# The first layer's pass as one sequence of 32 equal chunks, with its start made ready beside the statistics

## The chip, the cores and the metric

One core of a Trainium2 chip. It has five engines with their own instruction queues: TensorE (PE in the profile), VectorE (DVE), ScalarE (ACT), GpSimd (POOL) and SyncE (SP, here only the issuer of transfers). They meet through semaphores. The time is the device time of one execution in microseconds (us), the median of three.

## What is computed

Two layers on an input x of 2 images, 384 channels, 128 by 128 pixels, fp32. The change concerns the first half of the first layer:

```python
qkv = einsum('bchw,oc->bohw', gn(x), w_qkv)     # 384 -> 1152 channels; gn: group norm, 32 groups per image
qkv = dwconv3x3(qkv, w_dw)                      # 3x3 per channel, zero rows and columns at the border
q, k, v = split(qkv)
q, k = l2norm(q), l2norm(k)                     # over all pixels of an image
attn = einsum('bhcn,bhdn->bhcd', q, k) * temperature
out = sum(a_i * topk_softmax(attn, k_i) @ v)    # four k_i
x = x + einsum('bchw,oc->bohw', out, w_proj)
x = x + layer1(gn(x))                           # 1x1, 8x8 FFT filter, 3x3, gelu gate, 1x1
```

## The kernel before

The work of the first layer is done in three blocks of instructions, each closed by a barrier of all engines.

**Statistics.** `norm_coefficients` (L116) gives the chain of small steps that turns the VectorE statistics into a scale and a shift per channel: VectorE aggregates (`aggregate`, L141), TensorE averages over groups, ScalarE takes one square root, and VectorE does the rest (the last is L165). Ahead of it SyncE loads x in 16 pieces of 3 MB (`st_x`, two buffers, L238), and VectorE takes `bn_stats` of each (L250). The chain runs once, for both images, after the last piece.

**The pass.** It goes over 8 rows of x at a time (a chunk, 1024 columns per channel tile; 1152 output channels are QT = 9 tiles of 128). For each chunk TensorE multiplies the normalised x by `w_qkv` in three fp32r products (high by high, low by high, high by low, 9 matmuls of 512 columns for half a tile, 18 halves j = 0 to 17), and ScalarE copies each half tile into the window `u` (10 rows of 130 columns per tile, 2 rows carried over from the chunk before by a transfer `u<-u`). From this window come the 3x3 taps. Six tiles (q and k, `TURNED`) are done on VectorE: ScalarE writes the centre tap into PSUM, VectorE adds the 8 others (`add_tap`, L773), the last into `y`; TensorE turns `y`, ScalarE copies it to `qkT` and takes its squares, and TensorE multiplies the q and k parts (gram), which VectorE adds up once per chunk (`add_gram`, L755). Two tiles (v) have their products made by ScalarE and added by GpSimd (`pool_y`, L707); the last tile (`LEAD`) is split between TensorE and GpSimd. v goes to DRAM (`v_scratch`). VectorE runs two taps (`EARLY`) ahead of the tile that it finishes. The order on each engine is written out by hand by j (`CENTRE_AT`, `TURN_AT`, `PRODUCT_AT` and so on).

Since an output row needs the row below it, chunk 0 of an image gives 7 rows, chunks 1 to 15 give 8, and a tail (c = C = 16) gives the last row. `rows_of_chunk` (L356) says which. So an image is 17 steps, and between the images the queues run empty: after chunk 15, GpSimd clears the row below (`clear_below`, L710), the six tiles of the tail go one after the other through ScalarE, VectorE, TensorE and ScalarE, the rows above are cleared (L733), and chunk 0 of the next image begins as the first one did. The pass begins by loading and splitting the weights (L738 to L742, VectorE), clearing `u` (L684, GpSimd) and loading, normalising and splitting chunk 0; TensorE waits for all of it (L454).

**The rest.** The attention weights, then v and x are read back 32 times (1.5 MB each) and the first layer's result is written; then the second layer.

## Time and profile before

| | |
|---|---|
| median of 3 runs | 3969.13 us (3967.85 to 3970.5) |
| the profiled execution | 3966.09 us, of which its span 3964.2 us |
| statistics and coefficients | 0 to 168.5 us |
| start of the pass to VectorE's first tap | 168.5 to 212.7 us |
| image 0's chunks 0 to 15, VectorE | 212.7 to 1210.9 us |
| tail, and start of image 1 | 1210.9 to 1258.5 us |
| image 1's chunks 0 to 15, VectorE | 1258.5 to 2251.5 us |
| tail, to the end of the block | 2251.5 to 2284.6 us |
| mean granted TensorE clock | 0.971 of full |

The span is from the first to the last instruction. A row of the trace in order of time gives the start, the time in us, the engine and line, the operation, output and input with their shapes, how many instructions it merges, and in brackets how long the engine had been idle before it and what ended that.

### The profile page before, as it was taken

Reading aid. Unit: us, or ns where it says so; the run is one execution under the profiler, and the core shown is the slowest. Engines: PE = TensorE matmul, PEld = TensorE weight load, DVE = VectorE, ACT = ScalarE, POOL = GpSimd, SP = SyncE. Lnnn points to the kernel's source line nnn. Section 1 sums busy time; section 2 is a strip of 40 time slices with the busy share of each in tenths; the row PEclk is TensorE's granted clock in tenths of the full one; section 3 lists DMA queues with packets and bytes.
Section 4 is the critical chain, followed back from the end, with each engine's and each line's share of the span. In section 5 each row is a group of like instructions: output and inputs, shape, how many; then the busy total and the mean of one; then the engine's idle time right before and its main releaser. Section 6 shows DMA issues by size and latency. Waiting matters only on the chain. (4 is left out here: it accounts for less than half of the span.)

```text
span 3964.2 us, 58128 instructions
## 1 busy us (share of the span) xinstructions
PE 3457.3 (87%) x18310; PEld 2772.3 (70%) x18310; DVE 3380.0 (85%) x3463; ACT 2802.0 (71%) x3995; POOL 2949.4 (74%) x1330
## 2 busy tenths in 40 slices
PE   0099999999996999999999669999899998999997
PEld 0087877878775878787788558888667765766664
DVE  6689999999996999999999866664888887788878
ACT  0078898888885988888889722224777776777774
POOL 0179898998985999989899745554777776777775
PEclk9999999999997999999999779999999999999998
DMA  7521212212121122121221169996133233332332
GB/s 319 226 78 62 72 68 71 78 63 71 69 71 38 63 78 72 67 72 62 73 69 60 40 235 382 382 382 256 62 144 143 111 127 114 126 143 112 126 127 100
DMA packets 195092, 496.80 MB, mean 125 GB/s; under 512 B 13013, under 2 KB 90213, under 8 KB 188645
## 3 DMA queue, kind: packets, MB, share of 16 engines
q1 hardware_dynamic: 182116, 444.48, 30.4%
q10 hardware_dynamic: 12800, 50.33, 3.2%
q8 instruction: 67, 1.10, 0.1%
q14 instruction: 109, 0.88, 0.1%
HBM read 305.64 MB, written 151.39 MB: 115 GB/s over the span
## 5 line engine op out<-in xcount | busy, mean ns | idle before, releaser
L773 DVE SCALAR_TENSOR_TENSOR banks<-u,taps,banks 128x1024 f32<-128x1024 f32 (+2 forms) x1428 | 1693.7, 1223 | 69.9 <-ACT banks L576 49.7
L707 POOL TENSOR_TENSOR pool_y<-pool_y,product 128x1024 f32<-128x1024 f32 (+1 forms) x544 | 1279.3, 2352 | 191.8 <-ACT product L576 111.3
L1580 POOL TENSOR_TENSOR p_x<-p_x,f_product 128x1024 f32<-128x1024 f32 (+1 forms) x272 | 616.3, 2266 | 188.9 <-ACT f_product L1492 162.4
L462 PE MATMUL banks<-x_high,wq_high 128*128 128x512 f32 x1728 | 726.5, 420 | 29.9 <-POOL x_low L690 29.9
L576 ACT ACTIVATE product<-u,taps 128x1024 f32<-128x1024 f32 (+1 forms) x680 | 747.1, 1126 | 5.4 <-POOL pool_y L707 3.9
L462 PE MATMUL banks<-x_high,wq_low 128*128 128x512 f32 x1728 | 684.2, 396 | 0.0
L462 PE MATMUL banks<-x_low,wq_high 128*128 128x512 f32 x1728 | 684.0, 396 | 0.0
L1633 DVE SCALAR_TENSOR_TENSOR banks<-f_u,taps,banks 128x1024 f32<-128x1024 f32 (+1 forms) x510 | 626.8, 1229 | 8.9 <-ACT banks L1492 1.2
L564 ACT COPY u<-banks 128x512 f32<-128x512 f32 x576 | 347.8, 604 | 181.8 <-PE banks L462 181.8
L462 PEld LDWEIGHTS banks<-x_high,wq_high 128*128 128x128 f32 x1728 | 327.9, 190 | 87.5 <-issue 29.9
L462 PEld LDWEIGHTS banks<-x_low,wq_high 128*128 128x128 f32 x1728 | 325.8, 189 | 79.8
L1112 POOL TENSOR_TENSOR low<-loaded,high 128x1024 fp32r<-128x1024 f32 x96 | 228.8, 2413 | 191.0 <-ACT high L1051 191.0
L462 PEld LDWEIGHTS banks<-x_high,wq_low 128*128 128x128 f32 x1728 | 328.2, 190 | 57.2
L478 PEld LDWEIGHTS banks<-u,lead_diag 128*128 128x128 f32 x2580 | 322.1, 191 | 57.7 <-ACT lead_y L626 23.4
L478 PE MATMUL banks<-u,lead_diag 128*128 128x128 f32 x2580 | 334.6, 276 | 17.5 <-ACT lead_y L626 9.5
L1568 POOL TENSOR_TENSOR low<-loaded,high 128x1024 fp32r<-128x1024 f32 x93 | 232.0, 2494 | 153.0 <-ACT high L1466 153.0
L490 PE MATMUL banks<-identity,y 128*128 128x128 f32 x1536 | 246.2, 283 | 112.7 <-DVE y L773 66.6
L1400 PE MATMUL banks<-wi_high,high 128*128 128x384 f32 x768 | 337.4, 439 | 4.6 <-POOL p_x L1563 3.5
L707 POOL TENSOR_TENSOR lead_y<-lead_y,product 128x1024 f32<-128x1024 f32 (+1 forms) x136 | 311.7, 2292 | 20.1 <-POOL pool_y L707 2.1
L1622 DVE TENSOR_TENSOR spectra<-banks,filt_sb 128x384 f32<-128x384 f32 x256 | 141.5, 553 | 199.5 <-PE banks L1415 196.1
L1492 ACT ACTIVATE f_product<-f_u,taps 128x1024 f32<-128x1024 f32 (+1 forms) x272 | 296.1, 1106 | 0.1
L1051 ACT CAST high<-loaded 128x1024 fp32r<-128x1024 f32 x96 | 94.4, 1047 | 284.2 <-DVE p_x L1206 236.2
(178 smaller groups left out, 6856.1 us busy)
## 6 DMA issues: line engine op xcount, KB each, us to landing
st_x<-in_x SPq DMA_DIRECT2D x16, 3072.0 KB, 10.1
a_x<-in_x SPq DMA_DIRECT2D x32, 1536.0 KB, 7.0
loaded<-v_scratch SPq DMA_DIRECT2D x32, 1536.0 KB, 9.6
p_x<-in_x SPq DMA_DIRECT2D x32, 1536.0 KB, 12.8
x_scratch<-p_x ACTq DMA_DIRECT2D x32, 1536.0 KB, 12.7
loaded<-x_scratch SPq DMA_DIRECT2D x32, 1536.0 KB, 9.6
p_x<-x_scratch SPq DMA_DIRECT2D x30, 1536.0 KB, 6.7
out<-p_x SPq DMA_DIRECT2D x30, 1536.0 KB, 5.7
```

The costliest lines, as they stand in the source:

```text
L462: last = nc.tensor.matmul(up[h], w[:, k, t * P:(t + 1) * P], xp[:, s, k, h * HALF:(h + 1) * HALF], start=(k == 0 and i == 0), stop=(k == T ...
L478: last = nc.tensor.matmul(lead_ps, lead_diag[:, tap, :], u[:, LEAD, r + tap // 3, tap % 3:tap % 3 + W], start=(tap == LEAD_TAPS[0]), stop= ...
L490: last = nc.tensor.transpose(turned[:, at * P:(at + 1) * P], y[:, d % 2, r * W:(r + 1) * W], identity[:])
L564: nc.scalar.copy(u[:, t, 2 + h * R // 2:2 + (h + 1) * R // 2, 1:1 + W], rows).then_inc(u_written, 1)
L576: return nc.scalar.activation(image(to, r0, r1), shifted(t, tap, r0, r1), ACT.Copy, scale=taps[:, t, tap:tap + 1])
L707: nc.gpsimd.tensor_tensor(to, to, product[:, ADDED.index((e, i)) % PRODUCTS, 0:r1 * W], ALU.add).then_inc(pooled, 1)
L773: nc.vector.scalar_tensor_tensor(image(to, r0, r1), shifted(t, tap, r0, r1), taps[:, t, tap:tap + 1], image(acc[d % 2], r0, r1), ALU.mult, ...
L1400: last = nc.tensor.matmul(s1_ps[j % 2], xp[:, odd, t, j * P:(j + 1) * P], w[:, t, :], start=(t == 0 and i == 0), stop=(t == T - 1 and i == 2))
L1492: return nc.scalar.activation(rows_of(to, rows), shifted(t, s, tap, rows), ACT.Copy, scale=taps[:, t, tap:tap + 1])
L1568: nc.gpsimd.tensor_tensor(in_blocks(x_low[:, s, t, :]), blocked(loaded[:, s, t, :]), in_blocks(x_high[:, s, t, :]).bitcast(F32), ALU.subtr ...
L1580: nc.gpsimd.tensor_tensor(to, to, product[:, i % PRODUCTS, 0:height(c) * W], ALU.add).then_inc(pooled, 1)
L1633: nc.vector.scalar_tensor_tensor(rows_of(to, rows), shifted(t, s, tap, rows), taps[:, t, tap:tap + 1], rows_of(acc, rows), ALU.mult, ALU.a ...
```

## The change

The images become one sequence of 32 chunks. Row 0 of both images is projected once, ahead of the sequence: TensorE multiplies the two rows together (9 tiles, 9 matmuls of 256 columns each), ScalarE puts image 0's into the window and image 1's into `opening`, which goes to DRAM (`first_rows`) with a row of zeros above it. Chunk c then takes rows 8c + 1 to 8c + 8 of x and gives rows 8c to 8c + 7; the last chunk of an image loads 7 rows, and its eighth is zero. At the end of image 0 the carry reads the two rows above image 1 from `first_rows` instead of from the window. There is no tail.

The weights, their split, 5 diagonal matrices instead of 9, the first rows and the first chunk are loaded, normalised and split in the statistics' block, on ScalarE's queue, ScalarE and GpSimd. The coefficients are worked out once per image: image 0's on VectorE after piece 1 of image 1 (the tenth of 16), image 1's after the last piece. `u` is cleared only at its two edge columns and first row. The first half of the diff, and the core of the second:

```diff
+    v_d = nc.dram_tensor("v_scratch", [B, T, P, H * W], F32).ap()
+    first_d = nc.dram_tensor("first_rows", [QT, P, 2 * W], F32).ap()
     x1_d = nc.dram_tensor("x1_scratch", [B, P, T, H * W], F32).ap()
...
+        w_high, w_low = early("wq_high", [P, T, 3 * CH], F32R), early("wq_low", [P, T, 3 * CH], F32R)
+        taps = early("taps0", [P, QT, 9])
+        lead_diag = early("lead_diag", [P, len(LEAD_TAPS), P])
+        chunk_x = early("a_x", [P, T, CW])
+        x_high, x_low = early("x_high", [P, 2, T, CW], F32R), early("x_low", [P, 2, T, CW], F32R)
+        junk = early("junk", [P, CW])
+        rows = junk[:, 0:T * B * W].rearrange("p (t n) -> p t n", t=T)
+        rows_high, rows_low = x_high[:, 1, :, 0:B * W], x_low[:, 1, :, 0:B * W]
+        x_loaded, rows_loaded = early_sem("a_x_loaded"), early_sem("a_rows_loaded")
+        normalised, rows_normalised = early_sem("a_normalised"), early_sem("a_rows_normalised")
+        high_ready, rows_cast = early_sem("a_high"), early_sem("a_rows_cast")
+        xn_ready, rows_split = early_sem("a_xn"), early_sem("a_rows_split")
         with ExitStack() as ctx:
             def sb(name, shape):
@@ -213,11 +239,12 @@
             PIECES = C // 2
             xs = sb("st_x", [P, 2, T, 2 * CW])
             partials = sb("st_partials", [P, B, C * T * 12])
...
-            vector, tensor, scalar = norm_coefficients(nc, ctx, "gn0", partials, group_avg,
-                                                       banks[:, 0, :], gn0)
+            steps = [norm_coefficients(nc, ctx, f"gn0{b}", partials, group_avg, banks[:, b, :], gn0, b, 1) for b in range(B)]
...
+                        if isinstance(c, int) and (b, c) == (1, 1):
+                            dve.wait_ge(st_used, PIECES)
+                            for step in steps[0][0]:
+                                step(dve)
+                            dve.sem_inc(coefs_known, 1)
...
                 dve.wait_ge(st_used, B * PIECES)
-                for step in vector:
+                for step in steps[1][0]:
                     step(dve)
+                dve.sem_inc(coefs_known, 1)
...
-                for step in tensor:
-                    step(pe)
+                for _, tensor, _ in steps:
+                    for step in tensor:
+                        step(pe)
...
-                scalar(act)
+                act.dma_start(wq_raw[:], wqkv.rearrange("(p t) o -> p t o", t=T)).then_inc(weights_loaded, 16)
+                act.dma_start(taps[:], wdw0.rearrange("(t p) k -> p t k", p=P)).then_inc(weights_loaded, 16)
+                for b in range(B):
+                    act.dma_start(rows[:, :, b * W:(b + 1) * W], xv[b][:, :, 0:W]).then_inc(rows_loaded, 16)
+                act.dma_start(chunk_x[:], xv[0][:, :, W:W + CW]).then_inc(x_loaded, 16)
+                def normalise(ap, b):
+                    return nc.scalar.activation(ap, ap, ACT.Identity, bias=gn0[:, b, 2:3], scale=gn0[:, b, 1:2])
+                act.wait_ge(weights_loaded, 32)
+                nc.scalar.copy(w_high[:], wq_raw[:]).then_inc(split, 1)
+                act.wait_ge(consts_loaded, 16 * 8)
+                for i, tap in enumerate(LEAD_TAPS):
+                    nc.scalar.activation(lead_diag[:, i, :], identity[:], ACT.Copy, scale=taps[:, LEAD, tap:tap + 1])
+                steps[0][2](act)
+                act.wait_ge(coefs_known, 1)
+                act.wait_ge(x_loaded, 16)
+                normalise(chunk_x[:], 0).then_inc(normalised, 1)
+                act.wait_ge(normalised, 1)
+                for k in range(T):
+                    nc.scalar.copy(x_high[:, 0, k], chunk_x[:, k]).then_inc(high_ready, 1)
+                steps[1][2](act)
+                act.wait_ge(rows_loaded, 16 * B)
+                for b in range(B):
+                    act.wait_ge(coefs_known, b + 1)
+                    normalise(rows[:, :, b * W:(b + 1) * W], b).then_inc(rows_normalised, 1)
+                    act.wait_ge(rows_normalised, b + 1)
+                    nc.scalar.copy(rows_high[:, :, b * W:(b + 1) * W], rows[:, :, b * W:(b + 1) * W]).then_inc(rows_cast, 1)
+            @block.gpsimd
+            def _(pool):
+                pool.wait_ge(split, 1)
+                nc.gpsimd.tensor_tensor(w_low[:], wq_raw[:], w_high[:].bitcast(F32), ALU.subtract).then_inc(split, 1)
+                for k in range(T):
+                    pool.wait_ge(high_ready, k + 1)
+                    nc.gpsimd.tensor_tensor(x_low[:, 0, k], chunk_x[:, k], x_high[:, 0, k].bitcast(F32),
+                                            ALU.subtract).then_inc(xn_ready, 1)
+                for b in range(B):
+                    own = slice(b * W, (b + 1) * W)
+                    pool.wait_ge(rows_cast, b + 1)
+                    nc.gpsimd.tensor_tensor(rows_low[:, :, own], rows[:, :, own], rows_high[:, :, own].bitcast(F32),
+                                            ALU.subtract).then_inc(rows_split, 1)
...
+            LAST = (R - 1) * W
+            CLEARED = 5
...
+            def over_images(engine, body):
+                for b in range(B):
+                    for c in (0, 1):
+                        body(b, c, c % 2)
+                    with engine.Fori(1, C // 2 - 2) as pair:
+                        for s in (0, 1):
+                            body(b, 2 * pair + s, s)
+                    for c in range(C - 4, C):
+                        body(b, c, c % 2)
...
+            def before(b, c):
+                if not (isinstance(c, int) and c == 0):
+                    return b, c - 1
+                return (b - 1, C - 1) if b else None
...
                 def load(b, c):
+                    n = LAST if last_chunk(c) else CW
                     after(sp, xn_ready, (b * C + c) * T)
                     end_waits(sp, passed)
-                    sp.dma_start(xs[:], xv[b][:, :, bass.ds(c * CW, CW)]).then_inc(x_loaded, 16)
-                load(0, 0)
+                    sp.dma_start(chunk_x[:, :, 0:n], xv[b][:, :, bass.ds(c * CW + W, n)]).then_inc(x_loaded, 16)
                 load(0, 1)
...
+                sp.wait_ge(cleared, CLEARED)
+                sp.wait_ge(rows_kept, QT)
+                end_waits(sp, passed)
+                sp.dma_start(first_d.rearrange("q p n -> p q n"), opening.rearrange("p q r w -> p q (r w)")
+                             ).then_inc(rows_stored, 16)
+                def carry(b, c, t):
+                    if not following(b, c):
+                        return
+                    if last_chunk(c):
+                        sp.wait_ge(rows_stored, 16)
+                    end_waits(sp, passed)
+                    source = first_d[t].rearrange("p (r w) -> p r w", r=2) if last_chunk(c) else u[:, t, R:UR, 1:1 + W]
+                    sp.dma_start(u[:, t, 0:2, 1:1 + W], source).then_inc(carried[t], 16)
+                def store(b, c, i, source):
+                    end_waits(sp, passed)
+                    sp.dma_start(v_d[b, i][:, bass.ds(c * CW, CW)], source).then_inc(v_stored[i], 16)
...
+                over_images(sp, chunk)
+                finish_pooled(B - 1, C - 1, 1)
...
+                passes = ((w_high, x_high, rows_high), (w_low, x_high, rows_high), (w_high, x_low, rows_low))
+                pe.wait_ge(rows_split, B)
+                for i, t in enumerate(ORDER):
+                    after(pe, rows_kept, i - 1)
+                    for k in range(T):
+                        for j, (w, _, xp) in enumerate(passes):
+                            last = nc.tensor.matmul(up[i % 2][:, 0:B * W], w[:, k, t * P:(t + 1) * P], xp[:, k, :],
+                                                    start=(k == 0 and j == 0), stop=(k == T - 1 and j == 2))
+                    last.then_inc(rows_ready, 1)
+                pe.wait_ge(rows_kept, QT)
...
-                    pe.wait_ge(gram_added, b * NC + C)
-                    convolve_lead(C, 0)
-                    for d in range(KT):
-                        turn(C, d, 0)
-                    for p in range(PAIRS):
-                        multiply_gram(C, p, (b + 1) * NC * R)
...
+                for i, t in enumerate(ORDER):
+                    act.wait_ge(rows_ready, i + 1)
+                    nc.scalar.copy(u[:, t, 1, 1:1 + W], up[i % 2][:, 0:W])
+                    nc.scalar.copy(opening[:, t, 1, :], up[i % 2][:, W:2 * W]).then_inc(rows_kept, 1)
+                act.wait_ge(cleared, CLEARED)
...
-                nc.gpsimd.memset(u[:], 0.0).then_inc(cleared, 1)
...
+                for edge in (0, UW - 1):
+                    nc.gpsimd.memset(u[:].rearrange("p q r w -> p (q r) w")[:, :, edge:edge + 1], 0.0).then_inc(cleared, 1)
+                nc.gpsimd.memset(u[:, :, 0, 1:1 + W], 0.0).then_inc(cleared, 1)
+                nc.gpsimd.memset(opening[:, :, 0, :], 0.0).then_inc(cleared, 1)
                 nc.gpsimd.memset(gram[:], 0.0).then_inc(cleared, 1)
...
                 def normalise(b, c):
+                    n = LAST if last_chunk(c) else CW
                     dve.wait_ge(x_loaded, (b * C + c + 1) * 16)
-                    nc.vector.tensor_scalar(xs[:], xs[:], gn0[:, b, 0:1], gn0[:, b, 1:2],
+                    if last_chunk(c):
+                        nc.vector.memset(chunk_x[:, :, n:], 0.0)
+                    nc.vector.tensor_scalar(chunk_x[:, :, 0:n], chunk_x[:, :, 0:n], gn0[:, b, 0:1], gn0[:, b, 1:2],
                                             ALU.subtract, ALU.mult).then_inc(normalised, 1)
```

## Rows read from the trace of the kernel before

**Rows 1.** Busy time by stretch (the first line names the columns).

```profile
core 0: us, PE busy (x) PEld busy (x) DVE busy (x) ACT busy (x) POOL busy (x), PEclk, DMA share, GB/s
20.00:158.60 138.60, 0.00 (x0) 0.00 (x0) 115.33 (x192) 0.00 (x0) 0.00 (x0) 1.00 0.84 335
168.50:212.70 44.20, 16.42 (x78) 13.86 (x79) 13.15 (x13) 8.24 (x13) 21.56 (x6) 1.00 0.33 113
272.00:1160.00 888.00, 843.37 (x5062) 712.14 (x5061) 877.54 (x713) 787.63 (x1158) 807.30 (x330) 0.99 0.20 70
1211.00:1258.50 47.50, 27.06 (x142) 22.41 (x143) 15.33 (x48) 20.16 (x60) 18.03 (x37) 0.71 0.06 21
2338.00:2733.00 395.00, 392.19 (x1716) 321.53 (x1714) 247.56 (x302) 96.70 (x98) 225.49 (x95) 1.00 0.95 363
```

**Rows 2.** VectorE in order of time, statistics: start us, us, instructions [idle before].

```profile
108.19 7.22 DVE L250 BATCH_NORM_STATS2 st_partials<-st_x 128x512 f32 x12 [2.52 <-DMA st_x<-in_x]
...
158.64 5.54 DVE L141 BATCH_NORM_AGGREGATE gn_own<-st_partials 128x2 f32<-128x576 f32 x2
...
168.29 0.17 DVE L165 TENSOR_SCALAR gn<-gn_var 128x2 f32<-128x2 f32 x1
```

**Rows 3.** VectorE in order of time, from the weights to the pass's first taps.

```profile
176.66 3.95 DVE L738 CAST wq_high<-qkT 128x3456 fp32r<-128x3456 f32 x1 [8.20 <-DMA taps<-in_wdw]
...
212.75 7.11 DVE L773 SCALAR_TENSOR_TENSOR banks<-u,taps,banks 128x896 f32<-128x896 f32 x6 [8.08 <-ACT banks L576]
```

**Rows 4.** TensorE in order of time, the pass's first matmuls.

```profile
196.28 0.77 PE L462 MATMUL banks<-x_high,wq_high 128*128 128x512 f32 x1 [29.85 <-POOL x_low L690]
...
200.63 0.39 PE L462 MATMUL banks<-x_high,wq_low 128*128 128x512 f32 x1
...
204.36 0.39 PE L462 MATMUL banks<-x_low,wq_high 128*128 128x512 f32 x1
...
204.59 1.28 PE L478 MATMUL banks<-u,lead_diag 128*128 128x128 f32 x10
```

**Rows 5.** VectorE groups by shape, of 200 to 272 and 272 to 1160 us.

```profile
L773 DVE SCALAR_TENSOR_TENSOR banks<-u,taps,banks 128x896 f32<-128x896 f32 x42 | 47.3, 1153 | 11.0 <-ACT banks L576 10.2
...
L773 DVE SCALAR_TENSOR_TENSOR banks<-u,taps,banks 128x1024 f32<-128x1024 f32 x599 | 747.5, 1286 | 10.4 <-ACT banks L576 2.3
```

**Rows 6.** VectorE in order of time, from image 0's last chunk on.

```profile
1207.95 1.81 DVE L773 SCALAR_TENSOR_TENSOR banks<-u,taps,banks 128x128 f32<-128x128 f32 x3 [2.93 <-ACT banks L576]
...
1209.66 1.28 DVE L773 SCALAR_TENSOR_TENSOR y<-u,taps,banks 128x1024 f32<-128x1024 f32 x1
...
1258.52 7.11 DVE L773 SCALAR_TENSOR_TENSOR banks<-u,taps,banks 128x896 f32<-128x896 f32 x6 [14.63 <-ACT banks L576]
...
1266.98 3.27 DVE L773 SCALAR_TENSOR_TENSOR banks<-u,taps,banks 128x896 f32<-128x896 f32 x3 [1.36 <-ACT banks L576]
```

**Rows 7.** VectorE, then GpSimd, in order of time, end of the pass.

```profile
2250.17 1.28 DVE L773 SCALAR_TENSOR_TENSOR y<-u,taps,banks 128x1024 f32<-128x1024 f32 x1
...
2259.84 0.55 DVE L755 TENSOR_TENSOR gram<-gram,banks 96x384 f32<-96x384 f32 x1 [8.39 <-PE banks L505]
...
2284.07 0.55 DVE L755 TENSOR_TENSOR gram<-gram,banks 96x384 f32<-96x384 f32 x1 [1.97 <-PE banks L505]
...
2235.25 19.84 POOL L707 TENSOR_TENSOR pool_y<-pool_y,product 128x1024 f32<-128x1024 f32 x8 [1.73 <-issue]
```

**Rows 8.** Transfers by kind: count, KB, median us to landing.

```profile
st_x<-in_x SPq DMA_DIRECT2D x16, 3072.0 KB, 10.1
...
a_x<-in_x SPq DMA_DIRECT2D x32, 1536.0 KB, 7.0
...
loaded<-v_scratch SPq DMA_DIRECT2D x32, 1536.0 KB, 9.6
...
loaded<-x_scratch SPq DMA_DIRECT2D x32, 1536.0 KB, 9.6
...
v_scratch<-pool_y SPq DMA_DIRECT2D x64, 512.0 KB, 2.7
```

More of the change, by code:

```diff
@@ L379, in nth_added @@
             def nth_added(b, c, e, i):
[L380 to L384 removed]
+                return (b * C + c) * len(ADDED) + ADDED.index((e, i))
             @block.sync
             def _(sp):
[L388 to L389 removed]
@@ new lines, in _, with project @@
+                pe.wait_ge(rows_kept, QT)
+                def project(b, c, s, j):
+                    m = (b * C + c) * STEPS + j
+                    t, h = ORDER[j // 2], j % 2
+                    after(pe, u_written, m - 1)
+                    for k in range(T):
+                        for i, (w, xp, _) in enumerate(passes):
+                            last = nc.tensor.matmul(up[h], w[:, k, t * P:(t + 1) * P], xp[:, s, k, h * HALF:(h + 1) * HALF],
+                                                    start=(k == 0 and i == 0), stop=(k == T - 1 and i == 2))
+                    last.then_inc(up_ready, 1)
@@ new lines, in convolve_lead @@
+                def convolve_lead(b, c, r):
+                    g = b * C + c
+                    if r == 0:
+                        pe.wait_ge(u_written, g * STEPS + 2)
+                    after(pe, lead_kept, g * R + r)
+                    if r == 0:
+                        after(pe, gram_added, g - 1)
+                    for i, tap in enumerate(LEAD_TAPS):
+                        last = nc.tensor.matmul(lead_ps, lead_diag[:, i, :], u[:, LEAD, r + tap // 3, tap % 3:tap % 3 + W],
+                                                start=(i == 0), stop=(i == len(LEAD_TAPS) - 1))
+                    last.then_inc(lead_ready, 1)
@@ L540, in _ @@
+                over_images(pe, chunk)
+                end = B - 1, C - 1
+                turn(*end, 2, 1)
+                for i in range(len(PIECES)):
+                    turn(*end, 3, i)
+                multiply_gram(*end, 1, B * C * R)
+                for d in (4, 5):
+                    for i in range(len(PIECES)):
+                        turn(*end, d, i)
+                multiply_gram(*end, 2, B * C * R)
+                multiply_gram(*end, 3, B * C * R)
             @block.scalar
@@ new lines, in _ @@
+                over_images(act, chunk)
+                end = B - 1, C - 1
+                pool_centre(*end, 1)
+                keep_turned(*end, 2, 1)
+                centre(*end, 5)
+                for d in (3, 4, 5):
+                    for i in range(4) if d == 3 else range(4, 8) if d == 4 else ():
+                        pool_product(*end, 1, i)
+                    for i in range(len(PIECES)):
+                        keep_turned(*end, d, i)
+                        if i == 0:
+                            square(*end, d)
@@ new lines, in convolve @@
+                def convolve(b, c, some):
+                    g = b * C + c
+                    for e, i in some:
+                        n = nth_added(b, c, e, i)
+                        if i == 0 and e == LEAD:
+                            pool.wait_ge(lead_kept, (g + 1) * R)
+                        elif i == 0:
+                            pool.wait_ge(pool_centred, g * 2 + e + 1)
+                        pool.wait_ge(products, n + 1)
+                        after(pool, pooled, n)
+                        to = lead_y[:] if e == LEAD else pool_y[:, e]
+                        nc.gpsimd.tensor_tensor(to, to, product[:, ADDED.index((e, i)) % PRODUCTS], ALU.add).then_inc(pooled, 1)
@@ L772, in add_tap @@
                         to, done = y[:, d % 2], y_ready
-                    nc.vector.scalar_tensor_tensor(image(to, r0, r1), shifted(t, tap, r0, r1), taps[:, t, tap:tap + 1],
-                                                   image(acc[d % 2], r0, r1), ALU.mult, ALU.add).then_inc(done, 1)
-                dve.wait_ge(cleared, 2)
-                normalise(0, 0)
+                    nc.vector.scalar_tensor_tensor(image(to), shifted(t, tap), taps[:, t, tap:tap + 1], image(acc[d % 2]),
+                                                   ALU.mult, ALU.add).then_inc(done, 1)
@@ L778, in _ @@
+                dve.wait_ge(cleared, CLEARED)
                 normalise(0, 1)
[L779 to L800 removed]
@@ L805, in late @@
+                over_images(dve, tiles)
+                add_gram(B - 1, C - 1)
+        begin.close()
         def late(name, shape, dtype=F32):
```

541 lines of the change are left out of this document (194 added, 347 removed).

## The prediction

> **What bounds the kernel now.** I read the busy times by stretch first [rows 1]. While the statistics run, VectorE is busy 115.3 of 138.6 us and the transfers move 335 GB/s at a share of 0.84: each piece of 3 MB lands 10.1 us after its issue [rows 8], there are two buffers, and `bn_stats` of a piece takes 7.2 us [rows 2], so the loop is set by the transfers, with some room on the queues. In the steady part of the pass (272 to 1160 us) VectorE is busy 877.5 of 888 us, GpSimd 807, ScalarE 788, and TensorE runs at full clock: VectorE's chain of taps sets the pace and nothing else comes close to making it wait. Two stretches have no bound at all: the 44.2 us from the coefficients to the first tap (VectorE busy 13) and the 47.5 us between the images (VectorE busy 15, mostly with taps of 128 columns). The order in time shows their ends: the last full tap of image 0 starts at 1209.66, the first of image 1 at 1258.52 [rows 6]; at the end of the pass the last full tap starts at 2250.17 and the block's last instruction at 2284.07 [rows 7]. After that comes a stretch bound by transfers (share 0.95), which the change touches only through the place of v in DRAM.
>
> **Part 1, the statistics get longer.** Two things are added. ScalarE's queue moves the weights (1728 KB), taps (40), first rows (384) and chunk 0 (1536), 3.8 MB in all, beside `st_x`. At the 335 GB/s of this stretch [rows 1] they cost 11.3 us if nothing hides them; hidden in the 16% that the queues are idle, and in the first microseconds, when SyncE is still issuing small constants, they cost nothing. The trace shows no two queues side by side at this place. I take 4 us, bounds 0 and 11.3: the transfers start first and meet the fewest pieces, but the pieces behind wait for a landing, not for bytes. The Trainium skill speaks against the cover (DMA: Bandwidth & Descriptors, Issuing engines are not separate DMA queues): transfers started from different engines end up on the same 16 DMA engines and interleave, so a second queue saves only issue time. By it the sum would take the full 11.3 us and the forecast be 7.3 us later; no run here has shown it yet.
>
> The second: image 0's coefficients now stand in VectorE's queue after the tenth piece. The chain of both images took from 158.64 to 168.46 us, 9.8 us, of which two aggregations 5.54 [rows 2]; for one image it is 9.8 - 2.8 = 7.05 us. Behind it waits the eleventh piece's `bn_stats`, for whose data VectorE was idle 2.52 us anyway [rows 2], so 4.5 us are left, and since each load waits for a buffer that `bn_stats` frees, they are not won back. Bounds 0 (if the loads catch up) and 7.05. The last piece then ends at 158.6 + 4 + 4.5 = 167.1. Image 1's chain, 7.05 us, ends at 174.1 instead of 168.5.
>
> **Part 2, from there to the first tap.** Behind the coefficients comes image 1's first row: normalise and cast on ScalarE, low part on GpSimd, each 384 columns. GpSimd takes 19.84 / 8 = 2.48 us for an add of 1024 columns [rows 7], so 0.9 us for 384; ScalarE's two steps I put at 0.6 each, below GpSimd's, and 0.8 for the barrier and the hand-overs: 2.9 us, 177.0. Image 0's row, and chunk 0 with its 3072 columns, are done earlier, under the statistics; if that cover went, they would stand here. Then the 81 matmuls of 256 columns. The trace has 512 columns at a pitch of 0.233 us at the full 2.4 GHz ((204.36 - 200.63) / 16), 0.435 us at the lower clock that the first ten run at after a long idle ((200.63 - 196.28) / 10), and ten of 128 columns in 1.28 us, 0.128 each or less [rows 4]. Between 0.117 (half of 0.233) and 0.128 I take 0.124: 81 give 10.0 us, the clock adds 2 (it rose 4.3 us after the first matmul, and half of that work is lost), and ScalarE's last copies and the hand-over 0.7, an estimate: 12.7 us, TensorE starts chunk 0 at 189.7. Beside it, GpSimd clears 4 strips instead of the window and SyncE loads chunk 1 from the block's first moment (7.0 us [rows 8]), neither on the path. From the first matmul to the first tap it was 212.75 - 196.28 = 16.5 us [rows 3, 4], of which 10 x 0.20 = 2.0 for the clock, which is now up: 14.5, so the first tap is at 204.2. What is removed from this place: loading and splitting the weights (to VectorE's cast at 176.66, 8.2 us of waiting [rows 3]), chunk 0's normalising and splitting, `u`'s full clearing. Gain: 212.75 - 204.2 = 8.5 us. With the bounds of part 1 it is -1.4 to 17.
>
> **Part 3, first tap to last full tap.** Before, 2250.17 + 1.28 - 212.75 = 2038.7 us. Removed: the time between the images, from 1210.94 to 1258.52 [rows 6], 47.6 us; the wait for the tail's centre tap, 2.93 us [rows 6], once per image, 5.9; the tail's two early taps of 128 columns, 1.81 - 1.28 = 0.53, twice, 1.1. Added: chunk 0 has 8 rows instead of 7; a tap of 1024 columns takes 1286 ns and one of 896 columns 1153 ns [rows 5], 48 taps of 0.133 us in each image: 12.8. VectorE's wait of 1.36 us in image 1's first chunk [rows 6] goes, since the pipeline is full, and 1 us of the like in image 0's, since a longer tile hides it: 2.4. The first rows from DRAM replace a carry of 2 rows; both are transfers of 128 KB that are needed one chunk later, so they cost nothing; the clearing of one row ahead of a normalise is a fraction of a microsecond. Sum: -47.6 - 5.9 - 1.1 + 12.8 - 2.4 = -44.2 us. It rests on image 1's chunk 0 being paced like any other chunk: on each queue it has the work of a steady chunk in the same order.
>
> **Part 4, the end.** Last full tap to the block's end was 2284.62 - 2251.45 = 33.2 us. Without the tail it is the path to the gram of chunk 15: 2260.39 - 2251.45 = 8.9 us. GpSimd may take over: its last 8 adds ended at 2255.09 [rows 7], 1.7 us of idle before them was for the cleared rows, and a store of 512 KB takes 2.7 us to land [rows 8]; with the issue about 9 us after the last tap, which itself comes 3.5 us sooner. I take 9.3. Gain 23.9 us.
>
> **Sum.** 8.5 + 44.2 + 23.9 = 76.6 us. The profiled execution, 3966.1 us (span 3964.2 and 1.9 around it), becomes 3889.5; the median of the runs lies 3.0 us above it, so 3892.5.
>
> **Rivals.** (a) *The start gives nothing back.* The 3.8 MB are paid in full, 11.3 instead of 4 us, and the whole chain of image 0, 7.05 instead of 4.5. For it: the share of 0.84 leaves 22 us of the queues' time in 138, but not as gaps that a piece under way could spare; against it: the extra load ends within the first third. Time: 3892.5 + 9.9 = 3902. The page's rule above leads to this one. (b) *The boundary isn't smooth.* GpSimd (91% busy) or ScalarE (89%) is behind at the end of image 0, or the rows from DRAM come late, and VectorE waits for half a tile each time: for it, VectorE's margin over GpSimd is 8% of a chunk of 62 us, 5 us; against it, the work per chunk doesn't change. Price 5 to 15 us, time 3898 to 3908. (c) *Less is added than I think*: the transfers hide wholly, the loads catch up; 8.5 us less, 3884. (d) *The other side: v in DRAM.* The stride of v's rows between partitions shrinks from 68 to 64 KB. The stretch that reads v back is bound by transfers, 395 us at a share of 0.95 [rows 1], and v is a third of its bytes, some 130 us. Were reads at a stride of 64 KB much slower, the gain could be eaten; it decides from 76.6 / 130, 59% slower. Against it: x in DRAM has the same 64 KB between channels, and `x_scratch` (192 KB between partitions) lands in the same 9.6 us as v does now [rows 8]. With 80% slower reads the time is 3997. (e) *The change doesn't do what it says*, the chunks of image 1 start late all the same because a wait runs across the boundary: without the 44.2 us of part 3, 3937.
>
> **Chances.** My forecast, 3885 to 3899: 0.50. (a) 0.20. (b) 0.10. (c) 0.14. (d) 0.02. (e) 0.04. A change of 0.2% is 8 us, about what a measurement of this kernel can tell from none. Faster by more than that in (a), (b), (c), (e) and the forecast: 0.97; slower 0.02, the same 0.01. The range takes in (a) to (c) with their bounds: 3875 to 3909.
>
> **What would show it.** In the profile of the changed kernel: the last `bn_stats` ends near 167 us (a: 174; c: 159); the matmuls of 256 columns start near 177 and last 12 us; the first tap of 1024 columns stands near 204; VectorE has no wait over 3 us between the images, and the first to the last full tap takes 1994 us; the last `add_gram` or the block's end stands near 2207; the stretch that reads v back takes as long as before. It would be wrong if the `bn_stats` loop grew by more than 16 us in all, or if VectorE stood idle for ScalarE's centre taps after chunk 15 of image 0.

## The result and the profile after

The changed kernel takes 3899.7 us (median of 4 runs, 3896.94 to 3900.09) against 3969.82 us before (4 runs): ratio 0.9823, 95% interval 0.9811 to 0.9835, 70 us faster. The prediction said 3892.5, range 3875 to 3909. The profiled execution took 3896.9 us, its span 3895.1.

The busy times by stretch, for the statistics, the pass and the read-back (columns as in [rows 1]):

```profile
core 0: us, PE busy (x) PEld busy (x) DVE busy (x) ACT busy (x) POOL busy (x), PEclk, DMA share, GB/s
28.50:107.40 78.90, 0.00 (x0) 0.00 (x0) 64.97 (x108) 0.00 (x0) 0.00 (x0) 1.00 0.88 349
209.00:2205.40 1996.40, 1878.04 (x11211) 1583.97 (x11210) 1974.33 (x1599) 1758.65 (x2577) 1785.15 (x732) 0.98 0.19 67
2268.20:2663.20 395.00, 392.74 (x1718) 321.98 (x1716) 245.26 (x302) 96.71 (x98) 226.08 (x95) 1.00 0.96 363
```

In the pass VectorE is busy 1974 of 1996 us, with no stretch left out at the boundary. In the read-back TensorE is busy 392.7 of 395 us, as it was before (392.2, [rows 1]); that stretch is no longer and no shorter.

VectorE in order of time, statistics:

```profile
28.55 7.22 DVE L277 BATCH_NORM_STATS2 st_partials<-st_x 128x6 f32<-128x512 f32 x12 [28.55 <-DMA st_x<-in_x]
...
107.45 7.22 DVE L277 BATCH_NORM_STATS2 st_partials<-st_x 128x6 f32<-128x512 f32 x12 [0.64 <-DMA st_x<-in_x]
114.59 2.74 DVE L141 BATCH_NORM_AGGREGATE gn_own<-st_partials 128x2 f32<-128x576 f32 x1
...
122.00 14.34 DVE L277 BATCH_NORM_STATS2 st_partials<-st_x 128x512 f32 x24 [0.47 <-DVE gn L165]
...
165.25 7.22 DVE L277 BATCH_NORM_STATS2 st_partials<-st_x 128x6 f32<-128x512 f32 x12 [0.98 <-DMA st_x<-in_x]
...
179.25 0.15 DVE L165 TENSOR_SCALAR gn<-gn_var 128x1 f32<-128x1 f32 x1
```

The first piece is 8.7 us later than the 19.84 us at which VectorE began before, the tenth 9.0 later than its 98.45. The transfers of the first microseconds show where the 8.7 come from; the kernel before, then this one (columns as above):

```profile
2.50:10.50 8.00, 0.00 (x0) 0.00 (x0) 0.00 (x0) 0.00 (x0) 0.00 (x0) 1.00 0.07 4
10.50:20.00 9.50, 0.00 (x0) 0.00 (x0) 0.16 (x1) 0.00 (x0) 0.00 (x0) 1.00 0.97 406
```

```profile
7.50:13.50 6.00, 0.00 (x0) 0.00 (x0) 0.00 (x0) 1.28 (x1) 0.00 (x0) 1.00 0.22 20
15.00:28.50 13.50, 0.00 (x0) 0.00 (x0) 0.00 (x0) 5.83 (x7) 7.46 (x1) 1.00 1.01 413
```

While the small constants, and in this kernel the taps, are on their way, the queues move next to nothing in both kernels (4 and 20 GB/s). Here the weights have gone ahead of that pause instead of filling it, and it ends 3 to 4 us later. After it both queues together move 413 GB/s, at which the first rows and chunk 0 (2.0 MB) take 4.8 us. Then image 0's coefficients stand in the queue (114.59 to 121.53), and the eleventh piece starts at 122.00 where it started at 108.19 [rows 2]: 13.8 us late, and the last ends 13.9 us late (172.47 against 158.61). TensorE, from the first rows to chunk 0, and VectorE's first taps:

```profile
182.16 0.55 PE L536 MATMUL banks<-x_high,wq_high 128*128 128x256 f32 x1 [4.72 <-PEq L232]
...
186.14 0.32 PE L536 MATMUL banks<-x_high,wq_high 128*128 128x256 f32 x1
...
193.62 0.28 PE L536 MATMUL banks<-x_low,wq_high 128*128 128x256 f32 x1
194.42 0.50 PE L547 MATMUL banks<-x_high,wq_high 128*128 128x512 f32 x1 [0.52 <-ACT product L618]
```

```profile
209.09 7.92 DVE L801 SCALAR_TENSOR_TENSOR banks<-u,taps,banks 128x1024 f32<-128x1024 f32 x6 [18.16 <-ACT banks L641]
```

The 81 matmuls of 256 columns take 11.7 us with the last one's tail: 0.221 us each for the first 18 ((186.14 - 182.16) / 18), then (193.62 - 186.14) / 62 = 0.121. The first tap comes 3.7 us sooner than before (209.09 against 212.75, [rows 3]). At the boundary, VectorE goes from image 0's last full tap (the first row) into image 1's chunk 0 without a wait (no time in brackets):

```profile
1201.94 1.28 DVE L801 SCALAR_TENSOR_TENSOR y<-u,taps,banks 128x1024 f32<-128x1024 f32 x1
1203.13 8.83 DVE L801 SCALAR_TENSOR_TENSOR banks<-u,taps,banks 128x1024 f32<-128x1024 f32 x7
```

and the end of the pass is that of a chunk; GpSimd's 8 adds (the row after it) end at 2210.11, and the last gram at 2214.79, 9.4 us after the last full tap, where the block's last instruction stood 33.2 us after it [rows 7]:

```profile
2204.10 1.28 DVE L801 SCALAR_TENSOR_TENSOR y<-u,taps,banks 128x1024 f32<-128x1024 f32 x1
2214.24 0.55 DVE L784 TENSOR_TENSOR gram<-gram,banks 96x384 f32<-96x384 f32 x1 [8.86 <-PE banks L583]
```

```profile
2190.25 19.86 POOL L757 TENSOR_TENSOR pool_y<-pool_y,product 128x1024 f32<-128x1024 f32 x8 [0.17 <-POOL pool_y L757]
```

Transfers by kind, the ones that changed:

```profile
loaded<-v_scratch SPq DMA_DIRECT2D x32, 1536.0 KB, 11.9
p_x<-in_x SPq DMA_DIRECT2D x32, 1536.0 KB, 14.8
...
a_x<-in_x ACTq DMA_DIRECT2D x1, 1536.0 KB, 26.7
...
junk<-in_x ACTq DMA_DIRECT2D x2, 192.0 KB, 15.0
...
taps<-in_wdw ACTq DMA_DIRECT2D x1, 40.5 KB, 15.3
```

Chunk 0's load takes 26.7 us to land beside `st_x` where a lone one takes 7.0 [rows 8], and the 192 KB of an image's first row take 15.0. v's and x's loads land later than the 9.6 and 12.8 us they took before.

### The profile page after: what moved, and what is told of

Same layout as the page of the kernel before. It is cut to its first block and busy times, and to the rows that moved or that the text cites. A ratio compares the mean times of both kernels' runs of the same rounds, so it can differ in the third digit from the quotient of the medians.

```text
span 3895.1 us, 57128 instructions
## 1 busy us (share of the span) xinstructions
PE 3460.1 (89%) x18375; PEld 2779.2 (71%) x18375; DVE 3353.9 (86%) x3368; ACT 2795.9 (72%) x3932; POOL 2926.2 (75%) x1269
## 5 line engine op out<-in xcount | busy, mean ns | idle before, releaser
L801 DVE SCALAR_TENSOR_TENSOR banks<-u,taps,banks 128x1024 f32<-128x1024 f32 x1344 | 1676.5, 1286 | 39.9 <-ACT banks L641 21.5
L757 POOL TENSOR_TENSOR pool_y<-pool_y,product 128x1024 f32<-128x1024 f32 x512 | 1265.4, 2472 | 185.4 <-ACT product L641 123.8
L641 ACT ACTIVATE product<-u,taps 128x1024 f32<-128x1024 f32 x640 | 734.3, 1175 | 1.6 <-POOL pool_y L757 1.6
L757 POOL TENSOR_TENSOR lead_y<-lead_y,product 128x1024 f32<-128x1024 f32 x128 | 308.4, 2409 | 18.7 <-POOL pool_y L757 2.0
L1441 PEld LDWEIGHTS banks<-inverse,spectra 128*128 128x128 f32 x1536 | 208.4, 192 | 120.1 <-issue 51.7
```

What stands on the lines that cost most here:

```text
L641: return nc.scalar.activation(image(to), shifted(t, tap), ACT.Copy, scale=taps[:, t, tap:tap + 1])
L757: nc.gpsimd.tensor_tensor(to, to, product[:, ADDED.index((e, i)) % PRODUCTS], ALU.add).then_inc(pooled, 1)
L801: nc.vector.scalar_tensor_tensor(image(to), shifted(t, tap), taps[:, t, tap:tap + 1], image(acc[d % 2]), ALU.mult, ALU.add).then_inc(done, 1)
L1441: last = nc.tensor.matmul(inv_ps[:, t * P:(t + 1) * P], spectra[:, j % 2, t * P:(t + 1) * P], inverse[:], start=True, stop=True)
```

## The experiments

Each starts from the changed kernel. Medians of the same kernel differ by a microsecond or two (the changed one was run again as the eighth: 3899.04), so small effects are read from the profile's stage times. Those vary too. The statistics' code of the changed kernel stands unaltered in four traces (the changed kernel, 5, 6 and 8): the tenth piece starts there between 107.45 and 109.18 us, the last between 165.25 and 167.00, and the first tap comes between 209.09 and 210.69. The changed kernel's own trace is the earliest of the four each time. A difference in a stage of under 2 us is therefore not told from none.

**1. ScalarE's transfers start after four pieces.**

```diff
+                act.wait_ge(st_used, 4)
                 act.dma_start(wq_raw[:], wqkv.rearrange("(p t) o -> p t o", t=T)).then_inc(weights_loaded, 16)
```

> The changed kernel with one wait more: ScalarE's five transfers start when four pieces of the statistics are used, not at once. In the changed kernel the first bn_stats starts at 28.55 us (before: 19.84), the tenth piece's at 107.45 (98.45): 9.0 us for 3.8 MB. Theory A (the bytes are paid wherever they go, since the loop waits for landings and both queues share the engines): the first bn_stats is back near 20 us, but the tenth starts at 107 to 110, the time stays within 2 us of the changed kernel's. Theory B (it is the start that is dear: the small transfers and the first pieces stand behind the weights; later the idle 16% of the queues take the bytes): the tenth starts at 99 to 103 and the kernel gets 4 to 8 us faster.

```profile
19.71 7.22 DVE L277 BATCH_NORM_STATS2 st_partials<-st_x 128x6 f32<-128x512 f32 x12 [19.71 <-DMA st_x<-in_x]
...
106.84 7.22 DVE L277 BATCH_NORM_STATS2 st_partials<-st_x 128x6 f32<-128x512 f32 x12 [2.79 <-DMA st_x<-in_x]
...
164.44 7.22 DVE L277 BATCH_NORM_STATS2 st_partials<-st_x 128x6 f32<-128x512 f32 x12 [0.74 <-DMA st_x<-in_x]
```

3895.65 us, ratio to before 0.9809 (0.9792 to 0.9825), which overlaps the changed kernel's. The first piece is back at 19.71, but the tenth starts at 106.84, against 107.45 and 108.00 in the changed kernel's two traces, and 8.4 us later than before the change: the delay has moved, not gone. Theory A, for the delay. The time misses its range: the median is 3.4 to 4.1 us below the changed kernel's where I expected 2 at most. The stage times don't explain that (the first tap is 0.3 us sooner than in the one trace, 1.5 than in the other), and the profiled execution was the slowest of this kernel's four, 3897.3 us; it stays open.

**2. The cover taken away: the transfers start after the last piece.**

```diff
+                steps[0][2](act)
+                act.wait_ge(st_used, B * PIECES)
                 act.dma_start(wq_raw[:], wqkv.rearrange("(p t) o -> p t o", t=T)).then_inc(weights_loaded, 16)
...
                 act.dma_start(chunk_x[:], xv[0][:, :, W:W + CW]).then_inc(x_loaded, 16)
+                steps[1][2](act)
...
-                steps[0][2](act)
                 act.wait_ge(coefs_known, 1)
...
-                steps[1][2](act)
                 act.wait_ge(rows_loaded, 16 * B)
```

> The cover taken away: ScalarE's five transfers start after the last bn_stats. The same instructions follow. If the early transfers cost 9 us and hide what they prepare, the last bn_stats ends at 163.5 us (172.5 in the changed kernel; image 0's coefficients, 4.8 us, stay), then come the transfers (10 us or more), ScalarE's cast (3), GpSimd's low part of the weights (7.5) and of chunk 0 (7), so the pass starts at 195 instead of 182 and the kernel is 12 to 16 us slower than the changed one. If the preparation is hidden anyway elsewhere (the rival), it is no slower, or 5 us faster.

VectorE, then GpSimd's work on the weights and chunk 0:

```profile
99.20 7.22 DVE L277 BATCH_NORM_STATS2 st_partials<-st_x 128x6 f32<-128x512 f32 x12 [0.81 <-DMA st_x<-in_x]
...
113.75 14.34 DVE L277 BATCH_NORM_STATS2 st_partials<-st_x 128x512 f32 x24 [0.47 <-DVE gn L165]
...
157.19 7.22 DVE L277 BATCH_NORM_STATS2 st_partials<-st_x 128x6 f32<-128x512 f32 x12 [0.89 <-DMA st_x<-in_x]
...
218.86 7.92 DVE L802 SCALAR_TENSOR_TENSOR banks<-u,taps,banks 128x1024 f32<-128x1024 f32 x6 [18.18 <-ACT banks L642]
```

```profile
175.39 7.48 POOL L335 TENSOR_TENSOR wq_low<-wq_raw,wq_high 128x3456 fp32r<-128x3456 f32 x1 [174.93 <-ACT wq_high L315]
182.82 6.95 POOL L338 TENSOR_TENSOR x_low<-a_x,x_high 128x1024 fp32r<-128x1024 f32 x3
```

3905.82 us, 6 to 7 slower than the changed kernel. With no early transfers the tenth piece starts at 99.20 (98.45 before) and the last piece ends at 164.41, 8.1 us sooner than in the changed kernel (8.8 than in its second trace): that is what the 3.8 MB cost. At 413 GB/s they take 9.1 us. Only image 0's coefficients remain: the eleventh piece starts 5.6 us late, of which 0.75 was there already, so 4.8. The preparation then lies open, GpSimd's low parts at its end, and the first tap comes at 218.86, 9.8 us later than in the changed kernel (8.6 than in its second trace) and 6.1 later than before the change. So the cover is worth 17 to 18 us and costs 8 to 9. Of the expected 12 to 16 us, 6 to 7 came by the medians, 9.6 between the profiled executions: the weights land first, and ScalarE's cast of them starts while chunk 0 is still on its way, where I had put all transfers ahead of it (GpSimd's first row starts at 175.39; by my sum it would have been 176.5).

**3. Image 0's coefficients, a step after each of four pieces.**

```diff
-                        if isinstance(c, int) and (b, c) == (1, 1):
-                            dve.wait_ge(st_used, PIECES)
-                            for step in steps[0][0]:
-                                step(dve)
-                            dve.sem_inc(coefs_known, 1)
-                    over_chunks(dve, PIECES, stats)
+                        if b == 1 and isinstance(c, int) and c < 4:
+                            if c == 0:
+                                dve.wait_ge(st_used, PIECES)
+                            steps[0][0][c](dve)
+                            if c == 3:
+                                dve.sem_inc(coefs_known, 1)
+                    if b == 0:
+                        over_chunks(dve, PIECES, stats)
+                    else:
+                        for c in range(PIECES):
+                            stats(c, c % 2)
```

> Image 0's coefficients not in one stretch after piece 1 of image 1, but one of the four steps after each of pieces 0 to 3, so TensorE's and ScalarE's answers come while bn_stats runs. The stretch delays the eleventh piece by 4.8 us in the changed kernel and the delay stays. Theory A (VectorE's stall is what delays the loads): the last bn_stats ends 3 to 4.5 us sooner, near 168 to 169.5, the kernel 3 to 4 us faster. Theory B (what stands between pieces is the transfers' own lateness): it ends at 172 as before.

```profile
107.45 2.74 DVE L141 BATCH_NORM_AGGREGATE gn_own<-st_partials 128x2 f32<-128x576 f32 x1
110.33 7.22 DVE L277 BATCH_NORM_STATS2 st_partials<-st_x 128x6 f32<-128x512 f32 x12
...
118.33 7.22 DVE L277 BATCH_NORM_STATS2 st_partials<-st_x 128x6 f32<-128x512 f32 x12
...
163.56 7.22 DVE L277 BATCH_NORM_STATS2 st_partials<-st_x 128x6 f32<-128x512 f32 x12 [2.43 <-DMA st_x<-in_x]
```

3894.9 us, ratio 0.9809 (0.9793 to 0.9825), 4.1 us under the changed kernel run again. The last piece starts at 163.56, where it starts at 165.25 to 167.00 with the coefficients in one stretch: 1.7 to 3.4 us won where 3 to 4.5 were expected. The round trips to TensorE and ScalarE are gone, but the aggregation (2.74 us at 107.45) stands ahead of a piece that had landed by then (no idle before 110.33), and that delay stays. Theory A's direction, at the low edge of its size or under it; against the changed kernel's own trace alone the 1.7 us would not be told from none.

**4. A dose: one more chunk on ScalarE's queue.**

```diff
+            extra = sb("st_extra", [P, T, CW])
+            extra_loaded = sem("st_extra_loaded")
...
+                act.dma_start(extra[:], xv[1][:, :, W:W + CW]).then_inc(extra_loaded, 16)
...
                 steps[1][2](act)
+                act.wait_ge(extra_loaded, 16)
```

> A dose: ScalarE's queue loads one more chunk of x (1536 KB) into a tile that nothing uses. 3.8 MB delayed the tenth piece by 9.0 us, 2.4 us per MB. Theory A (bytes): 1.57 MB more add 3.5 to 4.7 us (4.7 at 335 GB/s), the last bn_stats ends near 176.5. Theory B (the cost is a matter of the start and of the small rows of 512 bytes): 0 to 1.5 us.

```profile
110.29 7.22 DVE L279 BATCH_NORM_STATS2 st_partials<-st_x 128x6 f32<-128x512 f32 x12 [1.56 <-DMA st_x<-in_x]
...
168.42 7.22 DVE L279 BATCH_NORM_STATS2 st_partials<-st_x 128x6 f32<-128x512 f32 x12 [1.21 <-DMA st_x<-in_x]
```

3900.84 us, ratio to before 0.9823 (0.9807 to 0.984), 1 to 2 us above the changed kernel. The tenth piece starts 2.8 us later than in the changed kernel's trace and the last 3.2, but against all four traces with the same statistics it is 1.1 to 2.8 and 1.4 to 3.2. That lies between the two theories, under A's 3.5 and mostly over B's 1.5; neither is met. The dose cost 0.7 to 2.0 us per MB, where the first 3.8 MB cost 8.1 to 9.0 us (2.1 to 2.4 per MB). At the 413 GB/s that both queues reach together a MB takes 2.4 us. So the first 3.8 MB were paid about in full, and the further 1.57 MB in part: some of the idle share did take them.

**5. The images not joined.** Equal chunks, no tail, the same start; but each image ends as the pass ends.

```diff
-                return (b - 1, C - 1) if b else None
+                return None
...
                     for c in range(C - 4, C):
                         body(b, c, c % 2)
+                    finish(b)
...
-                        after_this = (b, c, d + 1) if d + 1 < KT else following(b, c) and (*following(b, c), 0)
+                        after_this = (b, c, d + 1) if d + 1 < KT else (None if last_chunk(c) else (b, c + 1, 0))
```

`finish(b)` holds, on each engine, what stood behind the loop for the last image; on VectorE also the next image's two early taps. The loading, normalising and splitting of image 1's chunk 0 stay under image 0's last chunk.

> One part undone: still 16 equal chunks per image, no tail, the same start, but the images are not joined: image 0 ends as the pass ends, and chunk 0 of image 1 begins behind it with nothing of chunk 15 among its work. In the changed kernel VectorE has no gap at the boundary; before it had one of 47.6 us with the tail in it. Theory A (the join and the missing tail each save their own share): after image 0's last full tap come the last gram (8.9 us, as at the end of the pass) and the first chunk's way to its first tap (14.5 us at the full clock, up to 16.5 at the lower), 23 to 26 us of gap, and 1 to 2 us of waits in chunk 0: the kernel is 24 to 29 us slower than the changed one, so of the 44 us of the boundary the join gives 25 and the tail 20. Theory B (the tail's chain of small steps was the whole cost, TensorE runs ahead anyway): under 12 us slower.

```profile
1208.29 1.28 DVE L806 SCALAR_TENSOR_TENSOR y<-u,taps,banks 128x1024 f32<-128x1024 f32 x1
1218.59 0.55 DVE L789 TENSOR_TENSOR gram<-gram,banks 96x384 f32<-96x384 f32 x1 [9.02 <-PE banks L587]
1233.03 7.92 DVE L806 SCALAR_TENSOR_TENSOR banks<-u,taps,banks 128x1024 f32<-128x1024 f32 x6 [13.89 <-ACT banks L646]
```

3921.82 us, 22.8 slower than the changed kernel beside it (3899.04), ratio to before 0.9877 (0.986 to 0.9895). VectorE's gap is 23.5 us (1209.57 to 1233.03), half of the 47.6 before the change. Theory A: the gap is within its 23 to 26 us, the time 1.2 us under its 24 to 29. The missing tail closes 24.1 us of the gap, as much as it takes off the end of the pass (from 33.2 to 9.4), and the join closes the other 23.5. Against the missing tail stand the longer taps of an eighth row in each chunk 0, 12.8 us by the prediction's sum. So of the 42 to 44 us that part 3 gave, the join has 23 and the equal chunks without a tail about 20.

**6. v's old stride in DRAM.**

```diff
-    v_d = nc.dram_tensor("v_scratch", [B, T, P, H * W], F32).ap()
+    v_d = nc.dram_tensor("v_scratch", [B, T, P, (H + R) * W], F32).ap()
```

> v's scratch in DRAM gets back its old stride of 68 KB per channel, the offsets stay. In the changed kernel a chunk of v lands in 11.9 us (median) instead of 9.6 and x in 14.8 instead of 12.8, though the stretch that reads them is no longer (449.1 against 448.4 us from first v load to the next stage's first). Theory A (the stride does it, but TensorE, busy 392 of 395 us, covers it): landing is back at 9.6, the time within 1.5 us. Theory B (a landing time moves with the phase of the other queue): it stays near 12, the time too. Theory C (v's place costs time): 3 us faster or more.

```profile
loaded<-v_scratch SPq DMA_DIRECT2D x32, 1536.0 KB, 9.0
p_x<-in_x SPq DMA_DIRECT2D x32, 1536.0 KB, 12.6
```

```profile
loaded<-v_scratch SPq DMA_DIRECT2D x32, 1536.0 KB, 13.7
p_x<-in_x SPq DMA_DIRECT2D x32, 1536.0 KB, 15.5
```

The first pair of rows is this kernel, the second the changed one beside it. 3897.49 us, ratio 0.982 (0.9803 to 0.9838), the changed one 3899.04, 0.9822: no difference that can be told. But the landing times are those of before the change, and at 64 KB all ten traces have them high (medians of 11.1 to 13.7 us, against 9.0 and 9.6). Theory A: the stride makes v's loads land 1.5 to 4.7 us later, and TensorE's 392 busy microseconds of 395 cover it.

**7. Four buffers of one chunk for the statistics.**

```diff
-            PIECES = C // 2
-            xs = sb("st_x", [P, 2, T, 2 * CW])
+            PIECES = C
+            BUFS = 4
+            xs = sb("st_x", [P, BUFS, T, CW])
...
-                        after(sp, st_used, b * PIECES + c - 1)
+                        after(sp, st_used, b * PIECES + c - BUFS + 1)
                         end_waits(sp, passed)
-                        sp.dma_start(xs[:, s], xv[b][:, :, bass.ds(c * (2 * CW), 2 * CW)]).then_inc(st_loaded[s], 16)
-                    over_chunks(sp, PIECES, load)
+                        sp.dma_start(xs[:, s], xv[b][:, :, bass.ds(c * CW, CW)]).then_inc(st_loaded[s], 16)
+                    for c in range(PIECES):
+                        load(c, c % BUFS)
```

> The statistics' loop with four buffers of one chunk (1.5 MB) in place of two of two chunks, the same bytes and the same space; image 0's coefficients after the fourth chunk of image 1, as before in place. Theory A (the loop is short of transfers in flight, not of bandwidth: each load waits for its buffer, so any delay of a landing or of VectorE stays): 54 MB at 365 to 380 GB/s are 142 to 148 us, the last bn_stats ends at 150 to 157 us (172.5 in the changed kernel), the kernel is 14 to 20 us faster. Theory B (335 to 349 GB/s is what these transfers give): it ends at 163 or later, under 9 us faster.

Its stretch of the loop, and VectorE in order of time:

```profile
12.00:150.00 138.00, 1.15 (x4) 1.00 (x4) 118.17 (x202) 11.91 (x12) 14.43 (x4) 1.00 0.97 379
```

```profile
24.91 3.66 DVE L279 BATCH_NORM_STATS2 st_partials<-st_x 128x6 f32<-128x512 f32 x6 [24.91 <-DMA st_x<-in_x]
...
102.37 2.74 DVE L141 BATCH_NORM_AGGREGATE gn_own<-st_partials 128x2 f32<-128x576 f32 x1
...
109.45 35.76 DVE L279 BATCH_NORM_STATS2 st_partials<-st_x 128x6 f32<-128x512 f32 x60
145.39 7.40 DVE L279 BATCH_NORM_STATS2 st_partials<-st_x 128x6 f32<-128x512 f32 x12 [0.18 <-DMA st_x<-in_x]
```

3876.78 us, 22.3 faster than the changed kernel beside it, ratio to before 0.9767 (0.9749 to 0.9784). The same bytes now come at 379 GB/s with the queues busy 0.97 of the time, and the last `bn_stats` ends at 152.8 us instead of 172.5. After the coefficients (102.37) VectorE finds buffers full and runs 35.8 us without a pause: here the stall is won back. Theory A; the range of 14 to 20 us was exceeded a little. The edit changes two things at once, the number of buffers and the size of a piece (the bytes in flight stay 6 MB), and it unrolls the loop; which of them gives the rate was not separated.

**8. The changed kernel again.**

> The changed kernel once more, beside the others on the same chip: 3896 to 3901 us.

3899.04 us (3895.51 to 3899.25), ratio 0.9822.

**9 and 10. Four buffers, with 1 and 3 added; and four buffers alone again.** Experiments 7, 1 and 3 in one kernel.

> Four buffers of one chunk (which ended the last bn_stats at 152.8 us instead of 172.5) together with the wait of e1 (ScalarE's transfers start when four chunks are used) and the spread coefficients of e3. Theory A (with four buffers the loop is bound by bytes at 379 GB/s, VectorE's delays are caught up): the first bn_stats is back near 12 to 16 us instead of 24.9, but 54 MB need 143 us anyway, so the last ends at 148 to 152 us and the kernel is within 4 us of the one with four buffers alone. Theory B (VectorE, which ran without a pause for the last 43 us, is the bound once it is late): its 117 us of bn_stats start 10 us sooner and 5 us of coefficients are spread, the last ends at 138 to 143 us, the kernel is 9 to 14 us faster than with four buffers alone.

> The kernel with four buffers alone once more, on the same chip: 3875 to 3878 us.

```profile
16.96 3.66 DVE L279 BATCH_NORM_STATS2 st_partials<-st_x 128x6 f32<-128x512 f32 x6 [16.96 <-DMA st_x<-in_x]
...
108.18 43.02 DVE L279 BATCH_NORM_STATS2 st_partials<-st_x 128x6 f32<-128x512 f32 x72
151.24 2.75 DVE L141 BATCH_NORM_AGGREGATE gn_own<-st_partials 128x2 f32<-128x576 f32 x1
```

3875.2 us, ratio 0.9763 (0.975 to 0.9777), against 3876.61, 0.9767 (0.9754 to 0.9781): the last `bn_stats` ends at 151.2 us, 1.6 sooner than in experiment 7 and 1.1 than in 10, though the first started 7 to 8 sooner. The numbers are theory A's (148 to 152 us, within 4 us). Its reason holds only in part: the bytes set the pace at first, but after 92 us VectorE never waits for a landing, and it runs the last 43.0 us without a pause, so at the end it is VectorE that has no time to spare. The two lie close together. The kernel is not told apart from the four buffers alone.

## Why the prediction was right, and where its size was off

**Direction and range** were right: 3899.7 in 3875 to 3909. It lies just outside the 3885 to 3899 of my own forecast, given 0.50, and nearer to rival (a)'s 3902 than to my 3892.5. The profiled execution came 7.4 us later than the sum's 3889.5 (3896.9): the first tap 4.9 (part 1's 5.4, less 0.4 in part 2), part 3 1.8, part 4 0.1, and 0.6 behind the block.

**Part 1** is the step that failed in size. The sum had the statistics 8.5 us longer, they are 13.9. The transfers cost 8.7 to 9.0 us in the changed kernel (8.1 by experiment 2) where I took 4. Two readings were wrong. I had counted the queues' idle 16% and the quiet first microseconds as cover. Experiment 1 shows that the price stays, 8.4 us, when the transfers are moved away from the start, and the transfers' rows show that at the start the pause was pushed back and not filled. And I had put the full price at 11.3 us by 335 GB/s, a mean that counts the pauses; at the 413 GB/s that both queues reach together it is 9.1 us, so the transfers were paid nearly in full. Why the idle share gave no cover is argued and not shown: with two buffers each load waits for its buffer, so what lands late delays the next load too. Experiment 7 fits that, but experiment 4's dose was paid only in part (1.1 to 3.2 of 3.8 us at 413 GB/s). Coefficients: 4.5 foreseen, 4.8 measured (113.75 less 108.19, less 0.75), and not won back, as foreseen. This is rival (a), given 0.20, in about half its size, 5.4 us for 9.9: its full payment of the transfers came true, at the lower price, its whole chain of 7.05 us did not. Of the rule of the Trainium skill (DMA: Bandwidth & Descriptors, Issuing engines are not separate DMA queues) the trace of the changed kernel agrees: the second queue was paid in the first one's time, 9.0 us, and chunk 0 took 26.7 us to land. Of the 11.3 us that the prediction put beside the rule, four fifths came.

**Part 2.** Right: from the coefficients' end to the first matmul 2.8 us (2.9), a pitch of 0.121 (0.124), chunk 0 from TensorE at 194.42 to the first tap 14.7 us (14.5), in all 29.7 us from 179.40 to 209.09 (30.1). What I had called the lower clock shows in the pitch alone, 0.221 and then 0.121 us: the granted clock reads 1.00 in both stretches, so the traces give the cost (1.8 us, 2 foreseen) and not its cause. The gain of 8.5 us became 3.7 by part 1 alone. That the preparation must be covered is shown by experiment 2: without the cover the first tap comes 6.1 us later than before the change.

**Part 3.** 1996.3 us from the first to the last full tap, 1994.5 foreseen (1995.1 in experiment 8's trace and 1994.4 in 6's); no wait at the boundary, so rivals (b) and (e) are out. Rival (c), 8.5 us less in part 1, is out by the 13.9. What the prediction had as one number is by experiment 5 two: 23 us for joining, about 20 for the missing tail.

**Part 4.** 9.4 us, 9.3 foreseen.

**The read-back.** I had called that stretch bound by transfers. It isn't: TensorE is busy 392 of 395 us. Rival (d) had its mechanism right in small: the stride of 64 KB makes v's loads land 1.5 to 4.7 us later (experiment 6). No cost can be told, because TensorE sets the pace (no wait of its own in that stretch), and not, as I argued, because x has the same stride.

## What to carry to other kernels

Don't count idle time on the DMA queues as cover beside a loop of two buffers: here 3.8 MB more were paid nearly in full (8.1 to 9.0 us of 9.1), early or late. Price added bytes by the rate of a stretch in which the queues have no pause, not by a mean. Halve the pieces and double the buffers first: here it was worth 22 us for the same bytes and space. It leaves no idle share (0.97), so whether more buffers would hide added bytes is not shown; no kernel with four buffers was run without the 3.8 MB. And joining two runs of a pipeline and dropping its odd last step are separate gains (23 and about 20 us here).

## What the hardware showed that I had not expected

- The same transfers, in the same order on ScalarE's queue, take far longer to land beside `st_x` than with nothing beside them (experiment 2): the 40 KB of taps 15.3 us for 7.3, 192 KB of rows 15.0 for 6.1, 1536 KB of chunk 0 26.7 for 8.2.
- Reading v at a stride of 64 KB between channels landed in 11.1 to 13.7 us (medians of ten traces), at 68 KB in 9.0 and 9.6, same bytes, same stretch. Which part of the memory does it, no run shows.
- Two transfers of 3 MB in flight gave 335 GB/s, four of 1.5 MB 379 over the loop and 410 while nothing but `st_x` moved (33 to 99 us, share of 1.03).
- The first 3 MB, issued at 5.3 us in the kernel before behind eight constants of 0.5 to 64 KB on the same queue, start to move at 10.5 us; from 2.5 us to then the queues move 4 GB/s. That the constants hold them up fits, and no run took them away.
